# A two-layer gated cross-attention network on one core: the second layer's cross-attention takes its sums out of PSUM transposed and its VectorE steps from one table, and a norm transpose in self-attention takes another slot

**Profile.** One profiled execution on the slowest core, in us unless ns is written; L12 is line 12 of the kernel. 1 busy time (PEld: TensorE's weight loads), 2 busy tenths in 40 slices (PEclk: granted clock), 3 DMA queues, 4 the chain that ended last, 5 costly groups with the idle time before them and its releaser, 6 DMA issues. The chain is left out here.

```text
span 1673.1 us, 56129 instructions
## 1 busy us (share of the span) xinstructions
PE 1345.0 (80%) x22797; PEld 851.9 (51%) x22798; DVE 1001.3 (60%) x2437; ACT 686.6 (41%) x1421; POOL 724.8 (43%) x1215
## 2 busy tenths in 40 slices
PE   4899999999967859999999976769898868704870
PEld 2555555555545625555555544545455536504860
DVE  3566666666636956777777756956656558621431
ACT  1445454545433226556665552214433323202430
POOL 2232323232322637787878774742222114342006
PEclk9999999999998979999999997989989979956995
DMA  4340000000001210000000002210100023201115
GB/s 106 109 116 22 13 20 16 22 13 15 10 19 32 81 52 11 22 22 16 18 22 19 12 12 73 63 40 24 32 28 22 21 74 95 58 32 48 54 55 140
DMA packets 129454, 69.41 MB, mean 41 GB/s; under 512 B 20312, under 2 KB 125356, under 8 KB 129212
## 3 DMA queue, kind: packets, MB, share of 16 engines
q1 hardware_dynamic: 127164, 61.75, 13.2%
q0 software_dynamic: 2048, 4.20, 0.8%
HBM read 41.80 MB, written 24.12 MB: 39 GB/s over the span
## 5 line engine op out<-in xcount | busy, mean ns | idle before, releaser
L595 ACT ACTIVATE space<-scores 128x512 f32<-128x512 f32 x576 | 314.1, 551 | 345.5 <-PE scores L454 259.0
L681 DVE TENSOR_REDUCE space<-scores 128x2 f32<-128x512 f32 (+1 forms) x512 | 308.7, 624 | 224.6 <-PE scores L454 153.0
L425 PE MATMUL scores<-space 32*128 32x256 f32 (+1 forms) x2304 | 197.9, 413 | 15.4 <-DVE space L681 9.6
L823 POOL TENSOR_SCALAR_AFFINE_SELECT space<-space 128x512 f32<-128x512 f32 x128 | 81.7, 638 | 290.5 <-ACT space L595 290.5
L835 POOL TENSOR_TENSOR space<-space 128x1024 f32<-128x1024 f32 x64 | 151.6, 2368 | 0.0
L454 PE MATMUL scores<-space 32*128 32x256 f32 (+1 forms) x2048 | 151.0, 359 | 0.1
L425 PEld LDWEIGHTS scores<-space 32*128 32x128 f32 x2304 | 94.9, 188 | 99.5 <-DVE space L681 75.2
L827 POOL TENSOR_SCALAR_AFFINE_SELECT space<-space 128x512 f32<-128x512 f32 x128 | 88.0, 688 | 72.7 <-ACT space L595 72.6
L1437 ACT ACTIVATE space<-scores,w_later_cols 128x512 f32<-128x512 f32 x96 | 65.4, 687 | 123.3 <-PE scores L1386 121.4
L401 PE MATMUL misc<-w_a_li_w,space 128*32 128x128 f32 x2048 | 73.2, 287 | 33.9 <-ACT space L1113 15.1
L454 PEld LDWEIGHTS scores<-space 32*128 32x128 f32 x2048 | 84.7, 188 | 17.3 <-issue 0.7
(11 more groups left out here) (306 smaller groups left out, 2883.3 us busy)
## 6 DMA issues: line engine op xcount, KB each, us to landing
space<-in_x SPq DMA_DIRECT2D x32, 128.0 KB, 2.3
x<-space SPq DMA_DIRECT2D x16, 256.0 KB, 3.1
space<-xx SPq DMA_DIRECT2D x32, 128.0 KB, 2.2
xo<-space SPq DMA_DIRECT2D x32, 128.0 KB, 1.9
space<-xo SPq DMA_DIRECT2D x16, 256.0 KB, 2.9
space<-xm SPq DMA_DIRECT2D x32, 128.0 KB, 2.2
space<-x SPq DMA_DIRECT2D x16, 256.0 KB, 3.5
sorted_in<-zeros SPq DMA_DIRECT2D x10, 256.0 KB
```

The costliest lines, as they stand in the source:

```text
L425: last = pe.matmul(a.score_bank(j)[:, 0:n], q[rows, e * P:(e + 1) * P], keys[rows, 0:n], start=not cut, stop=True, skip_group_check=True)
L595: act.activation(pt[:, 2 * pair:2 * pair + 2, lo:S], a.score_banks(pair)[:, :, S + lo:2 * S], ACT.Exp, bias=0.0, scale=1.0)\
L681: last = dve.tensor_reduce(out[:, c % 2, 2 * pair:2 * pair + 2], banks[:, :, 0:n], AX.X, ALU.max, negate=True)
L823: pool.affine_select(out=block, in_=block, compare_op=ALU.is_ge, fill=0.0, base=0, pattern=[[0, 4], [1, P]], channel_multiplier=-1).then_i ...
```

**Starting point.**

| what | value |
|---|---|
| median of three runs | 1682.2 us (1678.05 to 1683.66) |
| the profiled execution | 1674.92 us, its span 1673.1 us, so 1.8 us lie around the span |
| busy in the span: TensorE, VectorE, ScalarE, GpSimd | 1345.0, 1001.3, 686.6, 724.8 us |
| part "d" (615 to 1000 us): TensorE, VectorE | 366.38, 270.04 of 385 us |
| part "f" (1126 to 1350 us): TensorE, VectorE | 199.69, 140.02 of 224 us |
| granted TensorE clock over the span | 0.925 |

**Task.**

```python
def _mha(x, y, wq, wk, wv, li1_w, li1_b, ..., causal):
    xn = _ln(x, lnx_g, lnx_b)
    yn = _ln(y, lny_g, lny_b)
    q = einsum('bsc,hcd->bhsd', xn, wq)          # H = 16 heads, D = 32
    k = einsum('btc,hcd->bhtd', yn, wk)
    v = einsum('btc,hcd->bhtd', yn, wv)
    a = softmax(einsum('bhsd,bhtd->bhst', q, k) * D ** -0.5, axis=-1)
    if causal: a = a * mask                      # after the softmax
    o = einsum('bhst,bhtd->bhsd', a, v)
    x_out = x + o @ li1_w + li1_b
    h = gelu(_ln(x_out, ln3_g, ln3_b) @ li2_w + li2_b)
    return x_out + h @ li3_w + li3_b
```

**Modification.** It has two parts that do not touch each other.

In `CrossAttention` the steps move into the same table as the pieces, marked by `None` in place of the bank, so that VectorE does both in the order in which the table has them; the other engines pass them by. In the even slot VectorE now does N, then U, then Y0; in the odd slot R0, T, M0, R1, M1, Y1. Further, both halves' sums are now made with `ones_cross[:, 0]`, so that they stand in rows 0 and 1 of each strip; VectorE takes each half's out of PSUM with a transpose (`dens` is twice as large), and U is a reciprocal alone, of the same 128 x 32 numbers. The copy, the add, the transpose in U and the semaphore `turned_den` are gone.

In `SelfAttention`, part "d" only, T moves from slot 5 to slot 4, behind Q3 and in the bank `misc`, and slot 5's N takes `turned[1]` in its place.

```diff
@@ class SelfAttention, SLOTS[4]
-            [(M, 1, -2), (Q, 3, 0, 1)], [(N, 0, 0, 0), (T, 0, 1, 1), (Y, 0, -2, 0)], [(Q, 0, 1, 1)], [(Y, 1, -2, 0)]],
+            [(M, 1, -2), (Q, 3, 0, 1), (T, 0, 1, 0)], [(N, 0, 0, 1), (Y, 0, -2, 0)], [(Q, 0, 1, 1)], [(Y, 1, -2, 0)]],
@@ class CrossAttention
-    SLOTS = [[(N, 0, -1, 1), (Q, 0, 1, 0), (Q, 1, 1, 1), (K, 0, 1, 0), (U, 0, -3), (R, 0, -3), (M, 0, -3), (Y, 0, -4, 0)],
-             [(V, 0, 0, 0), (T, 0, 2, 1), (R, 1, -3), (M, 1, -3), (Y, 1, -4, 0)]]
+    SLOTS = [[(N, 0, -1, 1), (U, 0, -3, None), (Q, 0, 1, 0), (Q, 1, 1, 1), (K, 0, 1, 0), (Y, 0, -4, 0)],
+             [(R, 0, -3, None), (V, 0, 0, 0), (T, 0, 2, 1), (M, 0, -3, None), (R, 1, -3, None), (M, 1, -3, None), (Y, 1, -4, 0)]]
@@ tensor_cross, values
-            pe.matmul(k.num[32 * j:32 * j + 32, S:2 * S], k.ones_cross[:, u], pt[:, j, :], ...)
+            pe.matmul(k.num[32 * j:32 * j + 32, S:2 * S], k.ones_cross[:, 0], pt[:, j, :], ...)
@@ vector_cross, save_denominators
-        wait(dve, s["turned_den"], b - 1)
-        part = k.num[:, S:2 * S]
-        if u == 0:
-            last = dve.tensor_copy(k.dens[:, b % 2], part)
-        else:
-            last = dve.tensor_tensor(k.dens[:, b % 2], part, k.dens[:, b % 2], ALU.add)
-        last.then_inc(s["den_saved"].sem, 1)
+        wait(dve, s["rden"], b - 1)
+        dve.transpose(k.dens[:, b % 2, u], k.num[:, S:2 * S]).then_inc(s["den_saved"].sem, 1)
@@ vector_cross, step U
-            wait(dve, s["rden"], b)
-            dve.transpose(k.den[:, 0:S], k.dens[:, b % 2]).then_inc(s["turned_den"].sem, 1)
-            wait(dve, s["turned_den"], b + 1)
             wait(dve, s["r_full"], 2 * b)
-            dve.reciprocal(k.rsum[:, 0], ...[:, :, 0:QUADS]).then_inc(s["rden"].sem, 1)
+            dve.reciprocal(...[:, 0:32] as (u q h), k.dens[:, b % 2] as (u q x)[:, :, :, 0:2]).then_inc(s["rden"].sem, 1)
@@ vector_cross, the loop over slots
         for kind, n, b, which in a.pieces(i):
-            piece(kind, n, b, which)
-        for kind, n, b in a.steps(i):
-            step(kind, n, b)
+            if which is None:
+                step(kind, n, b)
+            else:
+                piece(kind, n, b, which)
```

More of the change, by code:

```diff
@@ L872, in __init__ @@
                     k_full=1, km_ready=1, v_full=1, v_ready=1, window=2, maxed=4, exped=4, split=5, turned_max=1, max_ready=1,
-                    pv_done=2, num_saved=2, den_saved=2, turned_den=1, rden=1, r_full=2, ot=2, y_full=2, res=2, biased=1,
+                    pv_done=2, num_saved=2, den_saved=2, rden=1, r_full=2, ot=2, y_full=2, res=2, biased=1,
                     ctx_in=16, cstats=1, caggr=1, ceps=1, crstd=1, cn=1)
@@ L881, in pieces @@
         b, v = divmod(i, 2)
-        return [(p[0], p[1], b + p[2], p[3]) for p in self.SLOTS[v] if len(p) == 4 and 0 <= b + p[2] < B]
-    def steps(self, i):
-        b, v = divmod(i, 2)
-        return [(p[0], p[1], b + p[2]) for p in self.SLOTS[v] if len(p) == 3 and 0 <= b + p[2] < B]
+        return [(kind, n, b + d, bank) for kind, n, d, bank in self.SLOTS[v] if 0 <= b + d < B]
     def is_unit(self, n):
@@ L1017, in values @@
         for j in range(4):
-            pe.matmul(k.num[32 * j:32 * j + 32, S:2 * S], k.ones_cross[:, u], pt[:, j, :], start=True, stop=True, skip_group_check=True)
+            pe.matmul(k.num[32 * j:32 * j + 32, S:2 * S], k.ones_cross[:, 0], pt[:, j, :], start=True, stop=True, skip_group_check=True)
         for j in range(4):
@@ L1070, in tensor_cross @@
         for kind, n, b, which in a.pieces(i):
-            piece(kind, n, b, which)
+            if which is not None:
+                piece(kind, n, b, which)
 def scalar_cross(act, a):
@@ L1157, in step @@
             wait(dve, s["den_saved"], 2 * (b + 1))
-            wait(dve, s["rden"], b)
-            dve.transpose(k.den[:, 0:S], k.dens[:, b % 2]).then_inc(s["turned_den"].sem, 1)
-            wait(dve, s["turned_den"], b + 1)
             wait(dve, s["r_full"], 2 * b)
-            dve.reciprocal(k.rsum[:, 0], k.den[:, 0:S].rearrange("p (q x) -> p q x", x=32)[:, :, 0:QUADS]).then_inc(s["rden"].sem, 1)
+            dve.reciprocal(k.rsum.rearrange("p n q c -> p (n q c)")[:, 0:32].rearrange("p (u q h) -> p u q h", u=2, q=8),
+                           k.dens[:, b % 2].rearrange("p u (q x) -> p u q x", x=32)[:, :, :, 0:2]).then_inc(s["rden"].sem, 1)
         if kind == a.R:
@@ L1165, in step @@
             wait(dve, s["ot"], 2 * (b - 1) + n + 1)
-            spread = k.rsum[:, 0, :, 2 * n:2 * n + 2].rearrange("p q c -> p c q").unsqueeze(3).to_broadcast([P, 2, 8, 32])
+            turned = k.rsum.rearrange("p n q c -> p (n q c)")[:, 16 * n:16 * n + 16].rearrange("p (q h) -> p h q", h=2)
+            spread = turned.unsqueeze(3).to_broadcast([P, 2, 8, 32])
             dve.transpose(k.rx[:, n], spread).then_inc(s["r_full"].sem, 1)
@@ L2054, in __init__ @@
         low, self.at = max(low, self.at), own
-        self.kx, self.vc, self.dens, self.qT4, self.ot2 = t(3, 256), t(2, 512), t(2, 256), t(3, 4, 256), t(2, 4, 256)
+        self.kx, self.vc, self.dens, self.qT4, self.ot2 = t(3, 256), t(2, 512), t(2, 2, 256), t(3, 4, 256), t(2, 4, 256)
         low, self.at = max(low, self.at), own
```

**Forecast.** TensorE is busiest, but part "f" was taken to wait for VectorE's order, not a rate. Order and tail -13.0, clock -9.6, part "d" +2 make -20.6 us from the 1682.2 median: 1662 us, range 1650 to 1677.

**Outcome.** Change in run time: -1.1%.

The changed kernel takes 1664.62 us, the median of four runs (1658.73 to 1665.46), beside 1681.85 us (1678.05 to 1683.66) for the kernel before, also four. The ratio is 0.9893, with a 95% interval of 0.9864 to 0.9922: 1.1% faster. Forecast were 1662.0 us, 1.2%. The profiled execution of the changed kernel took 1665.46 us, the slowest of its four, where that of before, 1674.92 us, was faster than any of the four timed beside it; so the two traces differ by 9.5 us, and the medians by 17.2. The mean granted clock is 0.925 in both traces.

A forecast was written before the change was run, and what follows sets the result against it.

The forecast's parts named there:

- Base: The whole sum was counted from the median of the runs shown, 1682.2 us, not the profiled execution's 1674.92 us.
- Part "f", even slot: Cross-attention: U ahead of Y0, R0 and M0 moved out; even to odd maxima 7.36 us in place of 8.72.
- Part "f", odd slot: Cross-attention: VectorE loses the wait for Y1, gains R0, M0 and a wait for T: 6.66 us, and sets the slot.
- Rival 2: Cross-attention: VectorE binds harder in the odd slot, batch 14.7 us, clock falls as before: 1678 us; chance 0.08.
- rival 3: Cross-attention: V's copy on ScalarE is late, Y1 still waits, batch near 15 us, 1681 us; chance 0.06.
- Ten batches: Part "f", batches 4 to 13: 0.92 us gained each, 9.2 us; batches 3 and 14 together about 1 us.
- The tail: Last batches of part "f": 4.47 us each in place of 5.85, 1.4 less, for two batches 2.8 us gained.
- The transposes out of PSUM: Part "f": 32 transposes reading PSUM charged nothing extra; the Trainium skill's estimate would be 2.1 us more.
- The clock: Part "f": four batches with the clock down cost 2.4 us each; TensorE pauses less, clock stays up: 9.6 us gained.
- Rival 1: Part "f": the falls of the clock stay, so 1671 us; chance 0.18.
- Part "d": Self-attention: T's move delays slot 5's maxima and the next window, 0.15 us a batch over 15 batches: 2 us lost.
- Rival 4: Slower: in part "d" the later M1 is held up by GpSimd's sum, 2.37 us a batch: 1698 us; chance 0.05.

The follow-up runs named there:

- the order alone: Kernel before with the new VectorE order in part "f", sums copied, added and transposed as before: 1664.41 us, ratio 0.9895.
- the second trace: Profile of a repeat run of the unaltered changed kernel on another chip, timed at 1662.26 us, ratio 0.9886 to the kernel before.
- the transposed sums alone: Changed kernel with VectorE's order and the self-attention of before, keeping only the new sums transposed out of PSUM: 1664.03 us, ratio 0.9885.
- cross-attention's edits alone: Changed kernel without the self-attention edit (T of part "d" left in slot 5): 1664.95 us, ratio 0.9898.

**Why the prediction was right, and where not.**

The forecast was 20.2 us below the median of before, and 17.2 came, inside the range. The mechanism of the order was right. The clock's was not: in both traces of the changed kernel the clock gave back far less than its term, so that the total came so near is in part luck. Step by step:

- **Base.** The sum was counted from the median of the runs and not from the profiled execution. That was right: by the profiled one, 1674.92, the forecast would have been 1654, below every run of the changed kernel. But the traces carry only 9.5 of the 17.2 us. Part "f" is 14.3 shorter in them, part "d" 0.2 (from its first window to its last: the batches of its middle are 0.03 longer each, its first and last ones shorter), and all that lies outside these two stretches took 5 us longer in the trace of after. The other 7.7 come from how the profiled executions lie to the medians of their kernels, and no trace shows in which part they are.
- **Part "f", even slot.** 7.36 us were forecast and 7.36 measured.
- **Part "f", odd slot.** 6.66 were forecast, 6.57 came; the wait for T is 0.39, for which I had taken 0.3. VectorE sets this slot, as forecast: taking R0 and M0 out of it made it shorter. Rival 2 (14.7 us a batch) fell by these rows, and so did rival 3, since Y1 no longer waits.
- **Ten batches.** 9.2 us were forecast. Nine intervals of 13.93 in place of 14.96 are 9.3, and the last one, to batch 14, is 13.24 in place of some 15 without its fall (17.44 less 2.45): 11.0. Batch 3 to 4, for which with batch 14 a gain of 1 us had been put down, lost 0.6 (13.73 us in the profile of the order alone, 13.13 before, neither slowed), and batch 14 to 15 gained 0.4. Together 10.8, where 10.2 were forecast.
- **The tail.** This term was mis-sized. Of 2.8 us, 0.1 came: from the last product for V to the next part it took 33.48 us before, at a clock of 0.85, and takes 33.41 at 0.83. VectorE's rows in the last batches of the changed kernel show it:

```profile
1335.10 0.29 DVE L1186 TENSOR_TENSOR space<-misc,space 128x128 f32<-128x128 f32 x1 [0.61 <-PE misc L401]
1336.25 0.45 DVE L1143 STREAM_TRANSPOSE space<-num 128x256 f32<-128x256 f32 x1 [0.86 <-PE turned L1017]
...
1339.29 0.28 DVE L1186 TENSOR_TENSOR space<-misc,space 128x128 f32<-128x128 f32 x1
1339.49 0.34 DVE L1150 RECIPROCAL space<-space 128x32 f32<-128x32 f32 x1
1340.77 0.29 DVE L1186 TENSOR_TENSOR space<-misc,space 128x128 f32<-128x128 f32 x1 [0.94 <-PE misc L401]
```

  From Y0 to Y0 it is 5.67 us, where 5.85 had been. My 4.47 had only Y0, R, M, R, M and Y1. Left out were the wait for the values (0.86), the sums' transpose (0.45) and U (0.34); Y0's matmuls, for which I had 1.08, are the wait of 0.94 before its add.
- **The transposes out of PSUM** were charged nothing, and cost nothing: L1143, out of PSUM, takes as long as L703 did (440 ns), by VectorE's groups by line in part "f":

```profile
L1143 DVE STREAM_TRANSPOSE space<-num 128x256 f32<-128x256 f32 x32 | 14.1, 441 | 3.7 <-PE turned L1017 3.7
```

- **The clock.** This step failed, in its reason and in its size. What the four falls cost was read rightly: 9.8 us in the trace of before (9.6 forecast), and between batches 4 and 14 of the first trace after none is left. But in the same trace 2.8 us were lost again in the slowed batch 3 to 4 and 3.7 in the opening at 0.56, so that 3.3 us are left of the 9.6; in the second trace nothing is. Stretches at 0.79 still there were named as a sign of being wrong, and they are there. The reason given was that TensorE pauses less, and the runs do not bear it out. With the transposed sums alone TensorE is busy 115.48 of 130.08 us, 0.89, and no batch is slowed; with the order alone, with cross-attention's edits alone and in the second profile of the changed kernel an undisturbed batch is busier (12.85 of 13.93, 0.92), and two, three and two batches are slowed. Rival 1, that they stay, was therefore half right: behind batch 3, the two profiles with batches of 14.96 us have four and five, the five with 13.93 us one, three, two, none and two. The rule of the Trainium skill that it named (page TensorE: Matmul & The Clock Gate, section on HAM oscillation: long idle stretches) does not account for these falls: in the second profile of the changed kernel TensorE's waits in the batch ahead of the first slowed one were 0.48 and 0.46 us.
- **Part "d".** A loss of 2 us was forecast, 0.15 a batch; it is 0.03, 0.4 us in all. T costs TensorE's window 0.24 us in slot 4 (2.99 from window to window, 2.75 before), and slot 5 gives 0.21 back (3.69, was 3.90). M1 is one of the reasons, 0.68 where it was 0.83. The maxima come 2.30 us behind the window of slot 5, in place of 1.31, and that window 0.24 later: 1.23, just under the 1.27 to 1.68 that the forecast gave without a shorter M1, and inside the 1.14 to 1.55 with one. There is no wait before Y0, as forecast. The order of time in the same slots:

```profile
788.82 0.71 PE L425 MATMUL scores<-space 32*128 32x256 f32 x8
788.93 0.54 DVE L743 TENSOR_SCALAR space<-misc,w_later_cols 128x256 f32<-128x256 f32 x1 [0.46 <-PE misc L531]
...
789.84 0.68 DVE L729 TENSOR_TENSOR space<-space 128x512 f32<-128x512 f32 x1
...
791.01 1.08 PE L401 MATMUL misc<-w_a_li_w,space 128*32 128x128 f32 x32
791.12 1.26 DVE L681 TENSOR_REDUCE space<-scores 128x2 f32<-128x512 f32 x2
...
792.51 0.71 PE L425 MATMUL scores<-space 32*128 32x256 f32 x8 [0.41 <-DVE space L681]
```

- **Rival 4** did not come about, and had M1's place the wrong way round. Before the change, M1 (784.68) starts in the last 0.3 us of a sum, and ends 0.54 behind that sum's end. The sum's row in before:

```profile
782.60 2.37 POOL L835 TENSOR_TENSOR space<-space 128x1024 f32<-128x1024 f32 x1
```

  After it, M1 runs beside no sum in the batches of the middle (789.84 in the rows above; the next sum begins at 793.08) and takes 0.68. So the move took M1 out of a sum, and that is why M1 became shorter. The mechanism is real. In the last batch M0, which is the same instruction for the first eight heads, falls into a sum, before and after alike, and is held to 0.55 us behind its end; in after:

```profile
992.55 2.35 POOL L835 TENSOR_TENSOR space<-space 128x1024 f32<-128x1024 f32 x1
...
992.83 2.62 DVE L729 TENSOR_TENSOR space<-space 128x512 f32<-128x512 f32 x1
```

  The norm showed it in every batch when it was moved beside the sum: slot 0 paid 1.57 us a batch for it, and the gain was gone.

Open is what makes a batch slow. All that was seen, from batch 3 on: batches of 14.96 and of 13.93 us were slowed now and then (in six of seven profiles), batches of 14.52 us (one profile), 13.33 (five) and 13.24 (one) in none. The length of TensorE's waits does not sort them: in a batch of 14.96 us they are 1.28, 0.36 and 0.46 us, in one of 14.52 they are 0.84, 0.37 and 0.46, in one of 13.93 they are 0.48 and 0.46, and in one of 13.33 a single 0.46. Whether the length of the batch decides, or the places of the pauses in it, no run tells apart.

**What to carry to other kernels.**

An order written out by hand is read from the idle time in front of each waiting instruction: the work queued behind it, whose inputs are there, belongs ahead of it, as much as the hole takes, and here the change put only U (0.33 us) there and left 3.5 us empty. Where two things hold the same slot, as T's place and the statistics in part "d", neither edit shows anything until both are made, so try them together before giving one up. And before an instruction of VectorE is moved, look at what GpSimd does at its old and its new place: here the norm and M were held to the end of a GpSimd sum, and the maxima, R and the statistics were not.

**What was not expected of the hardware.**

- A fall of the clock costs about as much as three batches' gain: 16.9 to 17.0 us for a batch of 13.93, 17.35 to 17.48 for one of 14.96. Slowed batches came behind one another, up to three in a row; in both profiles with batches of 14.96 us they came back after two that were not slowed.
- Two edits, each worth 1.1% alone, were worth 1.1% together: in their profiles the one had most of its gain from falls of the clock that did not come, the other from shorter batches, and with both some falls were there again.
- VectorE's norm took 2.65 us in place of 1.17 beside GpSimd's sum, to the end of that sum, and M0 2.62 in place of 0.68 in the last batch; the maxima out of PSUM did not grow, and neither did R and the statistics, which work in SBUF.
